# A vision-tower layer in fp32 on one core: the causal filter over tokens as a product modulo x^36 - i, on six groups of batches

## The edit

The images are split into six groups of 3, 2, 3, 2, 3 and 3; a group has its images' 36 patch tokens (108 or 72 rows) and the first also one row for the class token. Since pixels are turned interleaved (the order of rows is image, row of patches, column of patches), a group is a slice of xT. The whole chain, from the patch product to the turned x4, runs group by group.

A polynomial product modulo x^36 - i, evaluated at the 36 roots, gives the filter on the 36 patch tokens. The normalised tokens are multiplied on TensorE by a table F of cosines and sines (which turns them as well), projected by W_in, multiplied by the filter's spectrum on VectorE (a complex product, three operations), projected by W_out in ten tiles, and brought back by a matmul with G, the transposed table. The class token is equal in all images, so its part of the filter's output is one matrix `ob`, added to the residual. No DRAM trip of the residual is left; h3 goes to DRAM and comes back in another layout, off the way to x4. The patch feed-forward runs in two halves of 8 images (248 columns), and the class experts are queued behind both of its up-projections. The K=1 bias matmuls become biases of activations or additions. ln1_w is multiplied in as xT is copied from PSUM, not into W.

Core of the diff:

```diff
-    PE_TAPS = [[0, 1, 2, 3, 4, 7, 8, 9], [0, 1, 2, 3]]
-    GP_TAPS = [[5] + list(range(14, 22)), [5] + list(range(23, T))]
-    VE_BOTH = [6, 10, 11]
+    NBG = [3, 2, 3, 2, 3, 3]
+    B0 = [0, 14, 3, 6, 8, 11]
+    UPB = [(0, 8), (8, 8)]
...
-            def tap(e, k, c0, c1, first):
-                lo = max(c0, k * NB)
-                dst, src = y[:, e, lo:c1], xp[:, e, lo - k * NB:c1 - k * NB]
-                if first:
-                    return v.tensor_scalar(dst, src, Kk[:, k, e:e + 1], None, MUL)
-                dve.wait_ge(vec_step, last[e])
-                return v.scalar_tensor_tensor(dst, src, Kk[:, k, e:e + 1], dst, MUL, ADD)
+            def multiply(g):
+                n = ROWS[g]
+                X = xbank(g)[:, :, 0:2 * n]
+                dve.wait_ge(t_X, 3 * (g + 1))
...
+                step(v.tensor_tensor(ya.rearrange("p e (q f) -> p e q f", f=S),
+                                     X.rearrange("p e (q f) -> p e q f", f=S),
+                                     kr[:, :, :].unsqueeze(2).broadcast_to([128, 3, 2 * NBG[g], S]), MUL))
+                k = step(v.tensor_tensor(yb.rearrange("p e (s c) -> p e s c", s=2),
+                                         X.rearrange("p e (s c) -> p e s c", s=2)[:, :, ::-1],
+                                         K2[:, :, :, 0:n], MUL))
...
+                v.tensor_tensor(Y[g // 2 % 2][:, :, ycols(g)], ya, yb, ADD).then_inc(Y_ready, 1)
...
+            def transform(g):
...
+                mm(dbank(g)[:, 0, 0:w], xs[0:R, g, 0:DL], table, True, True)
+                mm(dbank(g)[:, 1, 0:w], xs[0:R, g, DL:], table, True, True).then_inc(t_d, 1)
+            def project_in(g):
...
+                mm(X[:, 0, 0:w], WinT[:, 0:128], L, True, False)
+                mm(X[:, 1, 0:w], WinT[:, 256:384], L, False, False)
+                mm(X[:, 2, 0:w], WinT[:, 128:256], L, True, False)
+                mm(X[:, 0, 0:w], WinR[0:DR, 0:128], Rm[0:DR], False, True).then_inc(t_X, 1)
+                mm(X[:, 2, 0:w], WinR[DR:128, 128:256], Rm[DR:128], False, True).then_inc(t_X, 1)
+                mm(X[:, 1, 0:w], WinR[0:DR, 256:384], Rm[0:DR], False, True).then_inc(t_X, 1)
+            def project_out(g):
...
+                for j, (pair, c0, n) in enumerate(PTILES[g]):
+                    for i, e in enumerate(EO):
+                        ins = mm(ps[0:n, 5 + g % 2, j * D:(j + 1) * D], Y[pair % 2][:, i, c0:c0 + n],
+                                 WoutT[:, e, :], i == 0, i == ET - 1)
+            def invert(g):
...
+                if g >= 4:
+                    mm(out_, gA0[0:CLS, 0:R], Psb[g % 2][0:CLS, 0], True, False)
+                    ins = mm(out_, gC1[0:CLS, 0:R], Psb[g % 2][0:CLS, 1], False, True)
...
+            transform(0)
+            pe.wait_ge(K_ready, 1)
...
+            transform(1)
...
+            project_in(0)
+            project_in(1)
+            transform(2)
+            project_out(0)
...
+            turn_x4(3)
...
+            pe.wait_ge(l_W1, 48)
+            up(0, [0, 1])
+            turn_x4(4)
+            turn_x4(5)
+            up(0, [2])
+            up(1, [0, 1, 2])
...
+            down(0)
...
```

More of the change, by code:

```diff
@@ L36, in vit_tower_kernel @@
     KC = NC * H2
+    HH = HID // 2
+    M2 = M // 2
     EPS5, EPS6 = 1e-5, 1e-6
[L38 to L43, removed]
-    PE_TAPS = [[0, 1, 2, 3, 4, 7, 8, 9], [0, 1, 2, 3]]
-    PE_PARTS = [4, 3, 1, 1, 1]
-    GP_TAPS = [[5] + list(range(14, 22)), [5] + list(range(23, T))]
-    GP_PARTS = [3, 4]
-    AC_PARTS = [8, 3, 2, 4, 1, 2]
-    VE_BOTH = [6, 10, 11]
[L53 to L65, removed]
+    NBG = [3, 2, 3, 2, 3, 3]
+    B0 = [0, 14, 3, 6, 8, 11]
+    NG = len(NBG)
+    ROWS = [n * S for n in NBG]
+    CLS = 3 * S
+    FULL = [CLS + 1] + ROWS[1:]
+    FC = 6 * S + 1
+    RW = 96
+    XC = NS - 2 * S + RW + 2
+    EO = [0, 2, 1]
+    C1 = -math.pi / 72
+    COEF = [C1 ** n / math.factorial(n) * (-1) ** (n // 2) for n in range(1, 14, 2)]
+    MAGIC = 12582912.0
+    QB = 4
+    NQ = NB // QB
+    QR = QB * NPT
+    UPB = [(0, 8), (8, 8)]
+    PT = 120
+    WARM, WARM2 = 7, 2
     ctx = ExitStack()
@@ L88, in vit_tower_kernel @@
         ident = sb("ident", [128, 128])
[L89 to L92, removed]
+        ones = sb("ones", [1, 128])
+        table_row = sb("table_row", [1, 2])
         eps5 = sb("eps5", [128, 1])
-        neg_half = sb("neg_half", [128, 2])
+        neg_half = sb("neg_half", [128, 1])
+        Fk = sb("Fk", [T, 2 * S + T])
+        pt = sb("pt", [128, 3])
+        blk = sb("blk", [128, 3])
+        tcol = sb("tcol", [128, 1])
+        vf = sb("vf", [128, S])
+        tb_v = sb("tb_v", [128, 2, S])
+        tb_n = sb("tb_n", [128, 2, S])
+        tb_s = sb("tb_s", [128, 2, S])
+        F = sb("F", [128, FC])
+        F2 = sb("F2", [2 * S, 4 * S])
+        GW = 3 * CLS + 1 + 2 * S + 1
+        G = sb("G", [PT, GW])
+        gC1, gA1, gA0 = G[:, 0:CLS], G[:, CLS:2 * CLS + 1], G[:, 2 * CLS + 1:3 * CLS + 2]
+        gB1, gB2 = G[:, CLS:CLS + 2 * S], G[:, 3 * CLS + 2:]
         pixel_area = sb("pixel_area", [128, NC * P * IMG])
         x_sb = within(pixel_area, 0, [BH, NC, P * IMG])
-        hid = within(pixel_area, 0, [128, M, PT])
-        hid_lo = within(pixel_area, M * PT, [CT, HID])
-        hid_hi = within(pixel_area, M * PT + HID, [128, HID])
+        hid = within(pixel_area, 0, [128, M, NB * NPT])
+        hid_lo = within(pixel_area, M * NB * NPT, [CT, HID])
+        hid_hi = within(pixel_area, M * NB * NPT + HID, [128, HID])
+        xT_area = sb("xT_area", [128, KC * XC])
+        xT = within(xT_area, 0, [128, KC, XC])
+        YA = within(xT_area, 0, [128, 3, 2 * CLS])
+        YB = within(xT_area, 6 * CLS, [128, 3, 2 * CLS])
+        Y = [within(xT_area, 12 * CLS, [128, 3, 4 * CLS]), sb("Y1", [128, 3, 4 * CLS])]
+        Psb = [within(xT_area, 24 * CLS + 2 * D * i, [PT, 2, D]) for i in range(2)]
+        W_area = sb("W_area", [128, KC * D])
+        W_sb = within(W_area, 0, [128, H2, NC, D])
+        h3q = within(W_area, 0, [QR, NQ, D])
+        W2_sb = sb("W2_sb", [128, M, D])
         line_area = sb("line_area", [128, NEXP * M * D])
@@ L174, in vit_tower_kernel @@
[L174 to L177, removed]
+        ms1 = sb("ms1", [BH, NW, 3])
+        ms1T = sb("ms1T", [3, NS])
+        st2 = sb("st2", [CLS, NG, 6])
+        ag2 = sb("ag2", [CLS, NG, 2])
+        ve2 = sb("ve2", [CLS, NG])
+        rs2 = sb("rs2", [128, NG])
+        h = sb("h", [CLS + 1, NG, D])
+        h2 = sb("h2", [CLS + 1, NG, D])
+        st3 = sb("st3", [CLS + 1, NG, 6])
@@ new lines, in load_W @@
+            def load_W(hh):
+                sp.dma_start(W_sb[:, hh].rearrange("p c d -> p (c d)"),
+                             tok_W.rearrange("(h p c) d -> h p (c d)", h=H2, c=NC)[hh]).then_inc(l_tokW[hh], 16)
+            load_x(0, 0)
+            load_W(0)
+            load_x(0, 1)
+            load_W(1)
+            load_x(1, 0)
+            load_x(1, 1)
+            for i, v in enumerate((A, Bp, C)):
+                sp.dma_start(ssm[:, i].rearrange("p e n -> p (e n)"), v.rearrange("(p e) n -> p (e n)", e=ET)
+                             ).then_inc(l_ssm, 16)
@@ new lines, in _ @@
+            save_h3(3)
+            sp.wait_ge(s_h3, 16 * 5)
+            load_h3(1)
+            save_h3(4)
+            save_h3(5)
+            sp.wait_ge(s_h3, 16 * 7)
+            load_h3(2)
+            load_h3(3)
+            for i in range(NCLS // 2):
+                sp.dma_start(h3c[32 * i:32 * (i + 1), :], h_dram[:, 2 * i:2 * (i + 1)]).then_inc(l_h3c, 16)
+            for q in range(NQ):
+                if q == NQ - 1:
+                    sp.wait_ge(oc_ready, 1)
+                    for i in range(NCLS // 2):
+                        sp.dma_start(out[:, 2 * i:2 * (i + 1)], oc[32 * i:32 * (i + 1)]).then_inc(s_out, 16)
+                sp.wait_ge(o_ready, q + 1)
+                sp.dma_start(out[QB * q:QB * (q + 1), NCLS:T], o[:, q, :]).then_inc(s_out, 16)
@@ new lines, in _ @@
+            for g in range(3):
+                residual_scales(g)
+            add_cls()
+            residual_scales(3)
+            add_ob(0)
+            add_ob(1)
+            residual_scales(4)
+            add_ob(2)
+            add_ob(3)
+            root4(0)
+            residual_scales(5)
+            add_ob(4)
+            root4(1)
+            add_ob(5)
+            for g in range(2, NG):
+                root4(g)
+            for g in range(NG):
+                b1 = B0[g] + NBG[g]
+                pool.wait_ge(x4T_ready, g + 1)
+                g_.tensor_scalar(xcR[0:DR, 0:3, B0[g]:b1], x4TT[0:DR, 1, B0[g]:b1, 0:NCLS]
+                                 .rearrange("p b (i j) -> p i b j", j=2), 1.0, 1.0, MUL, MUL).then_inc(xRc_ready, 1)
@@ L501, in _ @@
+            pool.wait_ge(l_b2, 16)
+            for q in range(NQ):
+                pool.wait_ge(l_h3q[q], 16)
+                g_.tensor_tensor(h3q[:, q, :], h3q[:, q, :], m0b2_bc[0:QR, :], ADD).then_inc(hq_ready, 1)
         @block.scalar
@@ new lines, in put_P @@
```

(238 more changed lines are left out.)

1416 lines of the change are left out of this document (637 added, 779 removed).

## The computation

```python
p = patches(x)                                   # 16 x 36 x 768, patch of 16x16x3
h = layernorm(layernorm(p, ln1) @ W + b, ln2)    # 16 x 36 x 192
h = concat([cls, h], axis=1) + pos               # 16 x 37 x 192

x1 = layernorm(h)                                # no weights
xn = gamma * x1 / (rms(x1) + 1e-6)
xp = xn @ W_in.T + b_in                          # 16 x 37 x 384
xc = causal_conv4(xp, conv_w)                    # 4 taps along the tokens
# diagonal state space, 16 states a channel, h_t = sigA*h + sigB*x_t, y_t = sum(h_t*sigC)
y = scan(xc, sigmoid(A), sigmoid(Bp), sigmoid(C))
h = h + (y @ W_out.T + b_out) + x1

x4 = layernorm(h)
patch_out = gelu(x4[:, 6:] @ m0_W1 + b1) @ m0_W2 + b2          # 16 x 31 tokens
for i in range(6):                               # class tokens: 2 of 5 experts each, top-1 gate
    cls_out[i] = gate-weighted sum of gelu(x4[:, i] @ A1_W[a] + A1_b[a]) @ A2_W[c] + A2_b[c]
out = h + concat([cls_out, patch_out], axis=1)
```

## Where the time went without the edit

| | |
|---|---|
| time, median of 2 | 118.94 us (118.01 to 119.87) |
| profiled execution | 117.58 us, span 115.8 us |
| PE / PEld busy | 94.3 / 77.8 us |
| DVE busy | 84.6 us |
| ACT busy | 55.4 us |
| POOL busy | 69.0 us |
| chain that ended last | DVE 40%, PE 19%, issue 5%, POOL 3%, DMA 3% |
| of it at single lines | DVE L833 (a tap) 22%, PE L986 (a matmul) 18% |
| mean granted clock of TensorE | 0.939 |

### Its profile

The page is one execution under the profiler, slowest core; times in us unless marked ns, Lnnn a source line. Parts: engine busy times, 40 slices in busy tenths (PEclk is TensorE's granted clock), DMA queues, the critical chain, the costliest instruction groups (busy, mean ns, idle before and its releaser), DMA issues.

```text
span 115.8 us, 1828 instructions
## 1 busy us (share of the span) xinstructions
PE 94.3 (81%) x564; PEld 77.8 (67%) x564; DVE 84.6 (73%) x239; ACT 55.4 (48%) x170; POOL 69.0 (60%) x111
## 2 busy tenths in 40 slices
PE   4949898999859889994399999999954029999980
PEld 4835696979658878793373598568843029979970
DVE  5076890899997758989969999999999990650020
ACT  5071966426045979900697978489450000024300
POOL 6930229899999994895886099998981000320000
PEclk9999999999976999999859999999999755999999
DMA  2999999999999995310000000000000000001011
GB/s 34 284 275 239 232 237 245 259 256 257 243 245 328 327 330 174 102 55 0 0 0 0 0 6 3 0 0 0 6 0 0 25 0 0 0 17 51 0 34 30
DMA packets 11965, 12.42 MB, mean 107 GB/s; under 512 B 2669, under 2 KB 10158, under 8 KB 11957
## 3 DMA queue, kind: packets, MB, share of 16 engines
q1 hardware_dynamic: 11733, 12.22, 41.6%
q0 software_dynamic: 224, 0.11, 0.5%
HBM read 11.41 MB, written 0.91 MB: 106 GB/s over the span
## 4 chain that ended last, share of the span: by engine, by line
DVE 40%; PE 19%; issue 5%; POOL 3%; DMA 3%; ACT 3%; SPq 3%; POOLq 1%; DVEq 0%
DVE tok_area L833 22%; PE ps L986 18%; DVE h L798 4%; SPq L325 3%; POOL r_tok L470 3%; DVE xT_area L895 2%; DMA r_scratch<-r 2%; DMA r_tok<-r_scratch 2%; DVE tok_area L867 1%; DVE st L885 1%; DVE tok_area L872 1%; ACT r L506 1%; DVE xT_area L881 1%; DVE st L722 1%; ACT xp L506 1%
## 5 line engine op out<-in xcount | busy, mean ns | idle before, releaser
L833 DVE SCALAR_TENSOR_TENSOR tok_area<-xp,Kk,tok_area 128x240 f32<-128x240 f32 (+9 forms) x72 | 36.6, 567 | 0.0
L464 POOL TENSOR_TENSOR powr_area<-powr_area,ptmp 128x384 f32<-128x384 f32 (+13 forms) x22 | 25.0, 1138 | 7.6 <-ACT ptmp L506 5.3
L506 ACT ACTIVATE ptmp<-xp,Kk 128x128 f32<-128x128 f32 (+13 forms) x66 | 19.4, 372 | 10.7 <-POOL powr_area L464 10.6
L986 PE MATMUL ps<-xp,diag 128*128 128x256 f32 (+3 forms) x72 | 16.8, 386 | 0.0
L986 PEld LDWEIGHTS ps<-xp,diag 128*128 128x128 f32 x72 | 14.1, 199 | 1.1
L986 PE MATMUL ps<-Wp_area,xT_area 128*96 128x192 f32 x72 | 13.3, 329 | 0.0
L986 PE MATMUL ps<-WoutT,tok_area 128*128 128x192 f32 (+2 forms) x30 | 7.3, 406 | 6.6 <-DVE tok_area L872 6.5
L986 PEld LDWEIGHTS ps<-WoutT,tok_area 128*128 128x128 f32 (+2 forms) x30 | 6.4, 233 | 7.8 <-DVE tok_area L872 6.7
L986 PEld LDWEIGHTS ps<-Wp_area,xT_area 128*96 128x96 f32 x72 | 11.1, 163 | 0.6 <-issue 0.6
L986 PE MATMUL ps<-xnT,WinT 97*128 97x192 f32 (+3 forms) x36 | 8.5, 396 | 2.6 <-ACT xnT L506 2.6
L986 PE MATMUL ps<-x4T,W_sb 97*128 97x256 f32 (+3 forms) x48 | 10.4, 371 | 0.0
(11 more groups left out here) (159 smaller groups left out, 166.4 us busy)
## 6 DMA issues: line engine op xcount, KB each, us to landing
A_sb<-in_L_ffn_A_W_dram SPq DMA_DIRECT2D x5, 576.0 KB
line_area<-in_L_ffn_A_W_dram SPq DMA_DIRECT2D x5, 576.0 KB, 10.9
pixel_area<-in_x_dram SPq DMA_DIRECT2D x3, 576.0 KB, 7.4
W_area<-in_L_tok_W_dram SPq DMA_DIRECT2D x1, 576.0 KB, 6.3
W_sb<-in_L_ffn_moe_W_dram SPq DMA_DIRECT2D x1, 576.0 KB
W_area<-in_L_ffn_moe_W_dram SPq DMA_DIRECT2D x1, 576.0 KB, 15.9
posb<-in_L_tok_pos_dram SPq DMA_DIRECT2D x1, 432.0 KB, 9.6
r_scratch<-r SPq DMA_DIRECT2D x6, 72.0 KB, 3.2
```

Source lines behind the costliest of these rows:

```text
L464: g.tensor_tensor(dst, dst, ptmp[:, b, :, lo - c0:n_], ADD).then_inc(prod_used, 1)
L506: return a_.activation(dst, src, ACT.Identity, **kw)
L833: return v.scalar_tensor_tensor(dst, src, Kk[:, k, e:e + 1], dst, MUL, ADD)
L986: return t.matmul(out_, lhsT, rhs, start=start, stop=stop, skip_group_check=True)
```

## A guess before measuring

VectorE's queue bound the kernel before; TensorE, near 90 us, would bound it after. Last turned group at 72 us, 31 us of TensorE give 103, last addition and store 3, span to time 3: 109 us, between 103 and 116.

## Measured

Run time went down by 10.1%.

The kernel after takes 106.51 us (median of 11) against 120.45 us before (median of 10). In some executions TensorE's granted clock was lower for longer stretches and the time some per cent longer; the ratio of those without it is 0.8995, 95% interval 0.8938 to 0.9051: 10% faster.

A forecast was written before the change was run, and what follows sets the result against it.

The forecast's parts named there:

- TensorE's work stays about the same, so the gain is its waiting: Whole kernel: TensorE's total stays near 90 us, so it becomes the bound and the gain is the waiting.
- VectorE's taps of 36.6 us make way for a complex product of about 14 us: VectorE in the filter: 36.6 us of taps go, three operations per group in six groups add about 14 us.
- The filter's coefficients come near 32 us, their spectrum near 35: Front of the kernel: fewer GpSimd jobs bring the coefficients from 35.7 to near 32 us, their spectrum near 35.
- From there 34 us of work for VectorE (products 14, norms and the rest 20) and much the same for TensorE: From the spectrum to the last turned x4: about 34 us of VectorE work, and TensorE much the same.
- The last turned group at 72 us: End of the filter's stage: last turned group near 72 us, with some loss from six in-order queues passing groups.
- 31 us of TensorE behind it: After the last turned group: up-projections 10.4 us less what was done ahead, down-projections 9, class experts 15; 31 us.
- The way to the other side: Transform to turned x4: at 8 to 9 us per group, feed-forward starts at 85 us, time 122; slower had 0.07.
- The clock: TensorE's gap before the late projection, kernel before: a lower granted clock was named, with no size given.
- 3 us between span and time: End of the sum: 3 us between span and measured time, taking 106 us of span to 109.

## Looking back

### Why the prediction was right, and where its steps were off

The main cause: the filter's taps no longer stand in the way of TensorE. Before, TensorE was busy for 94.3 of 115.8 us; it idled for 8.0 us in the stretch from 76 to 94.7 us alone, 6.5 us of it in one wait for the last taps and their merge, and everything behind the late projection came after that. After, it is busy for 95.2 of 106.9 us. Its idling fell by 9.8 us, its work rose by 0.9 us, and the spans differ by 8.9 us. With nearly all taps of the last 240 tokens left out of the kernel before, its quickest execution took 107.0 us, beside 116.9 us for the quickest of the kernel before on the same chip; the kernel after has a median of 106.5 us. With only VectorE's share of those taps left out the ratio was 0.935, about 8 us.

How much of the gain is TensorE's clock stays open beside this. In the profiled execution before, TensorE was granted half of the full clock in three stretches, 13.7 us together, and was busy in 10.3 us of them; in nine of 11 executions of the kernel after the mean granted clock was 0.995 or more. Up to about 5 us may be due to this (an estimate: half of the 10.3 us). Only the last of the three stretches lies in and behind TensorE's wait for the taps; why the other two are there is not known.

Point by point:

- *TensorE's work stays about the same, so the gain is its waiting.* Right in kind. The forecast had a total near 90 us, though the terms that it names (94.3 us before, less 16.8 us of taps, plus 22 us of transforms, larger projections, inverse and tables) add up to 99.5 us; for the rest it gave none. Measured were 95.2 us in a trace where the clock dipped. With half of each input projection left out, 5.5 us of matmuls, TensorE was busy for 86.1 us at a mean clock of 0.998, which makes about 91.6 us for the whole kernel (an estimate). So the 90 us came close, but not out of the terms given.
- *VectorE's taps of 36.6 us make way for a complex product of about 14 us.* Right. Twelve operations of 648 elements took 0.83 us each and six of 432 elements 0.60 us, 13.6 us in all.
- *The filter's coefficients come near 32 us, their spectrum near 35.* The coefficients came at 30.2 us, but the first product began at 37.7 us. The term that was mis-sized is the way in between: TensorE had the last two groups' patch products and the tables queued ahead of the first transform, and did not reach it before 32.5 us. About 1 to 2 us of it are the clock's dip in this execution: eight records of the last patch products took 2.82 us, where eight of them took 1.55 us at 23.7 us of the same trace.
- *From there 34 us of work for VectorE (products 14, norms and the rest 20) and much the same for TensorE.* From 37.6 to 77.5 us VectorE was busy for 27.0 us, so the norms and the rest were 13 us and not 20, and TensorE for 35.2 us, 5.3 us of it in up-projections done early. The amounts are not equal: TensorE has more to do. Yet each still paces the other. Leaving out the complex product's cross terms (9.1 us of VectorE) saved 2.6 us, leaving out half of the input projection (5.5 us of TensorE) saved 2.1 us, and both together 7.2 us. With half of the input projection left out alone, TensorE waited 5.1 us for VectorE.
- *The last turned group at 72 us.* It was 77.5 us, the largest miss. Of it, 2.7 us are the late start. The rest fits the stretch between 61 and 77.5 us, where TensorE was busy for 12.7 of 16.5 us and about 5 us of its matmuls belonged to the up-projection.
- *31 us of TensorE behind it.* It was 25.6 us, which balances the miss before. The experts took about 12 us, not 15 (1.1 us of the difference are bias matmuls of the experts, which the change itself removes), and about 5 us of up-projection were already done, where 3.4 us had been allowed for. That the two misses cancel is partly the kernel's order, since work that TensorE does early, in the waits of the last groups, is missing later, and partly luck.
- *The way to the other side*, six groups at 8 to 9 us each through fixed queues, did not occur: from the first product to the last turned group it took 77.5 - 37.7 = 39.8 us, 6.6 us a group, and the groups overlap.
- *The clock.* The forecast named the lower clock in TensorE's gap before the late projection but gave it no term. Behind the gap the twelve records of the late projection took 3.90 us at the low clock and 2.22 us when the gap was filled with 28 idle matmuls instead of 4. Over the whole kernel this was not decided: the ratio was 1.008, interval 0.996 to 1.020, but the only execution of 14 at a clock like that of the three quickest of the kernel before took 116.3 us, beside their 117.35 to 118.81 us. The Trainium skill, TensorE: Matmul & The Clock Gate, section Part 1: The HAM clock gate, says that the clock is gated by how busy the array has been; the rows behind this gap agree with that. The stretch at 0.50 from 33 to 50 us, in which TensorE was busy for 15.85 of 17.00 us (the kernel before with nearly all of the last 240 tokens' taps left out), does not follow from it.

The forecast of 109 us was 2.5 us above the median. It had set 3 us between span and time, by subtracting the profiled span from the median of other executions; the profiled execution before took 117.58 us for a span of 115.8 us, 1.8 us more, and in the executions of the kernel after it is 2 us, 104.5 us of span and 106.5 us of time. That accounts for 1 of the 2.5 us.

### What to carry to other kernels

When work of one kind is spread over three engines, the engine that waits for the merge is the one to read: its idle time in that stage is what a better algorithm can win, and it does not matter that it does the same amount of work as before. Where two engines in a pipeline pace each other, cut the work of both: here 9.1 us off one saved 2.6 us, and 5.5 us off the other 2.1 us, but both 7.2 us. Compare the granted clock of the two kernels too, and don't book all of a gain as waiting that ended. A sum of stages can come out right with two terms off in opposite directions, so check the time at which each stage begins.

### What the runs showed of the hardware

VectorE's taps and GpSimd's additions slowed each other, as if they took turns rather than ran side by side. Three rows of the timeline of before, GpSimd's addition first:

```profile
81.44 3.67 POOL L464 TENSOR_TENSOR powr_area<-powr_area,ptmp 128x240 f32<-128x240 f32 x1
```
```profile
78.42 1.15 DVE L833 SCALAR_TENSOR_TENSOR tok_area<-xp,Kk,tok_area 128x240 f32<-128x240 f32 x1
...
81.68 0.45 DVE L833 SCALAR_TENSOR_TENSOR tok_area<-xp,Kk,tok_area 128x240 f32<-128x240 f32 x1
```

While VectorE ran one tap of 0.45 us after the other, from 81.2 us on, one addition of GpSimd was stretched to 3.67 us; with VectorE's taps of the last 240 tokens left out, the two additions of this form took 0.78 us on average:

```profile
L465 POOL TENSOR_TENSOR powr_area<-powr_area,ptmp 128x240 f32<-128x240 f32 x2 | 1.6, 776 | 1.0 <-ACT ptmp L507 0.9
```

While GpSimd ran its additions one behind the other, between 74 and 81 us, VectorE's taps of the same size took 1.05 us and more. Over the trace the 22 additions took 25.0 us, and 19.2 us without those taps of VectorE. The Trainium skill, SBUF — State Buffer, section SBUF: two separate sides, describes a port pair that VectorE and GpSimd take in turns, each for a whole instruction; the trace agrees with that. An engine's share of a split filter thus costs the other engine time. That fits the about 8 us which leaving out VectorE's taps alone saved, more than GpSimd's end at 87.5 us in the trace before had seemed to allow.

TensorE's clock was also low while it was busy. In the profiled execution of the kernel before with nearly all taps of the last 240 tokens left out, TensorE was busy for 6.35 of 6.93 us from 35.67 us on, at a granted clock of 0.50:

```profile
35.67:42.60 6.93, 6.35 (x22) 5.77 (x21) 3.68 (x16) 3.95 (x17) 6.93 (x20) 0.50 1.11 327
```

The same stretch of the kernel before was granted 0.92. Ahead of it, the two kernels are the same, and yet their clocks up to 35.67 us were 0.92 and 0.97. What makes the difference is not known from these runs. The four executions of that kernel took 107.0 us at a mean granted clock of 0.951 and 110.9 to 118.1 us at 0.868 to 0.891.
